# The first tile of step one worked ahead, inside the last tile of step zero

## What was changed

While step zero's last products run, TensorE makes the logits of step one's tile 0 in the chunks 0 to 2, and the last chunk after the last keys. VectorE takes them and ScalarE applies the exponential, still in step zero's block. The three coarse levels of that tile are then done by VectorE, where ScalarE and GpSimd did them; the other tiles' levels stay as they were. The queries of step one's tiles 0 and 1 are loaded in step zero.

```diff
--- before.py
+++ after.py
@@ -89,7 +89,7 @@
 
 
     FIRST_BISECTIONS = (1, 0)
-    LEVELS = [[r + f] + [r + a] * (T - 1) for r, f, a in zip(ROUGH, FIRST_BISECTIONS, ACT_BISECTIONS)]
+    LEVELS = [[r + f if r == 0 else 0] + [r + a] * (T - 1) for r, f, a in zip(ROUGH, FIRST_BISECTIONS, ACT_BISECTIONS)]
 
     def levels_before(q, t):
 
@@ -694,6 +694,7 @@
                 eng.wait_ge(S(name), per * i.n + more)
 
         z_sb = xk_sb[:, :]
+        nxt = Idx(0, 0, T, 6)
 
         with nc.Block() as block:
 
@@ -707,7 +708,12 @@
                             .then_inc(S2("at_loaded")[j.slot], 16)
                     for ahead in ((2, 3) if i.static and i.t == -2 else (3,)):
                         m = i + ahead
-                        if m.inside(T):
+                        if first and T <= m.t < T + 2:
+                            after(sp, "negmax", m + -1)
+                            sp.wait_ge(S("qo_stored"), 16 * 2)
+                            for h in range(2):
+                                sp.dma_start(qs[m.slot][h * DA:(h + 1) * DA, :], q_d[1, m.t - T]).then_inc(S2("q_loaded")[m.slot], 16)
+                        if m.inside(T) and (first or m.t >= 2):
                             after(sp, "negmax", m + -1)
                             for h in range(2):
                                 sp.dma_start(qs[m.slot][h * DA:(h + 1) * DA, :], q_d[s, dyn(m)]).then_inc(S2("q_loaded")[m.slot], 16)
@@ -928,7 +934,8 @@
                             sums(j, n)
                     if not first:
                         if m.inside(T):
-                            exponentials(m)
+                            if m.t > 0:
+                                exponentials(m)
                             for n in range(0, 2):
                                 sums(m, n)
                         if j.inside(T):
@@ -943,6 +950,8 @@
                     if j.inside(T):
                         for n in STEPS[NT + 1]:
                             sums(j, n)
+                    if first and i.t == T + 1:
+                        exponentials(nxt)
                     if m.inside(T):
                         if first:
                             exponentials(m)
@@ -1257,13 +1266,36 @@
                             nc.vector.scalar_tensor_tensor(out=yall[:, t, :], in0=yall[:, t, :], scalar=ly[:, t, :], in1=x1_in[:, t, :],
                                                            op0=ALU.mult, op1=ALU.add).then_inc(sem("out_done"), 1)
 
+                def coarse_search(j):
+
+                    ch = Chain(dve, "step_coarse")
+                    p, t, lim = pb[j.third][:, 0:WSUB], rough_t[j.third], over[j.third][:, 5:6]
+                    dve.wait_ge(S("exp"), j.n + 1)
+                    nc.vector.tensor_scalar(targets[j.third][:, :], mass[j.third][:, 0:1], NUCLEUS, None, ALU.mult)
+                    ch.link(nc.vector.tensor_scalar(lim, mass[j.third][:, 0:1], (1.0 - NUCLEUS) * WSUB / N, None, ALU.mult))
+                    for e in range(ROUGH[1]):
+                        up, down = math.exp(MOVES[1][e]), math.exp(-MOVES[1][e])
+                        to = t[:, e + 1:e + 2] if e < ROUGH[1] - 1 else thr[j.third][:, 2:3]
+                        ch.link(nc.vector.scalar_tensor_tensor(out=below[:, 0:WSUB], in0=p, scalar=t[:, e:e + 1], in1=p,
+                                                               op0=ALU.is_lt, op1=ALU.mult, accum_out=below_sum[:, :]))
+                        ch.link(nc.vector.tensor_scalar(factor[:, :], below_sum[:, :], lim, up - down, ALU.is_le, ALU.mult))
+                        ch.link(nc.vector.scalar_tensor_tensor(out=to, in0=factor[:, :], scalar=down, in1=t[:, e:e + 1],
+                                                               op0=ALU.add, op1=ALU.mult))
+                    dve.sem_inc(S("p_ready"), 1)
+
                 def body(i):
                     if i.inside(T):
                         settle(i, search(i))
                     else:
-                        take_logits(i + 2, 0, NL)
+                        if first or i.t > -2:
+                            take_logits(i + 2, 0, NL)
                         spread(i + -1)
                         add_z(i + -2)
+                        if first and i.t == T:
+                            take_logits(nxt, 0, 3)
+                        if first and i.t == T + 1:
+                            take_logits(nxt, 3, NL)
+                            coarse_search(nxt)
                     if not first and i.static and i.t == T - 1:
                         for u in range(2):
                             dve.wait_ge(S2("y_done")[u], T - 1)
@@ -1294,6 +1326,20 @@
                             nc.tensor.matmul(pt_ps[c % 2][:, h * CW:h * CW + w], qs[j.slot][r, :], keys[r, s * HW + c0:s * HW + c0 + w],
                                              start=True, stop=True).then_inc(S("logits_psum"), 1)
 
+                def logits_ahead(c):
+
+                    last, (c0, w) = Idx(0, T - 1, 0, 6), LCH[c]
+                    pe.wait_ge(S2("q_loaded")[nxt.slot], 32 * (nxt.use + 1))
+                    pe.wait_ge(S("qk_done"), T if c == len(LCH) - 1 else T - 1)
+                    pe.wait_ge(S("logits_free"), NL * T + max(0, c - 1))
+                    if c < 2:
+                        sl, use = last.ring(NT, NT - 2 + c)
+                        pe.wait_ge(S2("pt")[sl], use + 1)
+                    for h in range(2):
+                        r = slice(h * DA, (h + 1) * DA)
+                        nc.tensor.matmul(pt_ps[c % 2][:, h * CW:h * CW + w], qs[nxt.slot][r, :], keys[r, HW + c0:HW + c0 + w],
+                                         start=True, stop=True).then_inc(S("logits_psum"), 1)
+
                 def count_flags(i, n):
 
                     pe.wait_ge(S("unsettled"), LOOKS * i.n + n + 1)
@@ -1340,8 +1386,12 @@
                                 transposes(c + 1)
                             if c >= 2 and m.inside(T):
                                 logits(m, c - 2, c - 1)
+                            if first and i.t == T and c >= 2:
+                                logits_ahead(c - 2)
                             product(c)
-                    if m.inside(T):
+                    if first and i.t == T:
+                        logits_ahead(2)
+                    if m.inside(T) and (first or m.t > 0):
                         logits(m, 2 if k.inside(T) else 0, len(LCH))
                     if k.inside(T):
                         pe.wait_ge(S2("xfb")[k.slot], 2 * (k.use + 1))
@@ -1388,6 +1438,8 @@
                                                             start=(c == 0), stop=(c == KD - 1))
                         last.then_inc(S("z_psum"), 1)
                 step_sweep(pe, body)
+                if first:
+                    logits_ahead(len(LCH) - 1)
 
     diffusion_step(0)
     diffusion_step(1)
```

## What the kernel has to compute

```python
h = relu(layernorm(x)); x = x + (adj != 0) @ (h @ W + b) / deg        # first layer
h = relu(layernorm(x))                                                 # X of the second layer, N = 3327, D = 256
Z = 0
for s in range(2):                                                     # the two diffusion steps
    logits = (Xa @ W1) @ W2 @ (Xa @ W3).T                              # N x N
    # per row: keep the largest softmax entries until their sum reaches 0.9, renormalise
    A = nucleus_softmax(logits, 0.9)
    Xf, Xb, Xa = Rf @ Xf, Rb @ Xb, A @ Xa
    Z = Z + Xf @ U1[s] + Xb @ U2[s] + Xa @ U3[s]
out = x + layernorm(X + Z) * gamma + beta
```

## Baseline

| what | value |
| --- | --- |
| median of 3 runs | 2332.01 us |
| profiled execution, its own time | 2333.33 us |
| its span | 2331.6 us |
| TensorE, busy | 1941.1 us (83%) |
| VectorE, busy | 1935.2 us (83%) |
| ScalarE, busy | 1690.1 us (72%) |
| GpSimd, busy | 803.0 us (34%) |
| mean granted TensorE clock | 0.952 of full speed |

### Profiler output for the unedited kernel

How to read it: one execution, slowest core, us unless ns; L and a number is a source line. 1 busy time by engine, 2 the same in 40 slices (tenths; PEclk the granted TensorE clock), 3 DMA queues, 4 the chain that set the end, 5 groups by cost and what they waited for, 6 DMA issues and landing times. The chain is left out here.

```text
span 2331.6 us, 32861 instructions
## 1 busy us (share of the span) xinstructions
PE 1941.1 (83%) x10002; PEld 1254.8 (54%) x10002; DVE 1935.2 (83%) x6082; ACT 1690.1 (72%) x1754; POOL 803.0 (34%) x1386
## 2 busy tenths in 40 slices
PE   2999853999999999999883788898898988888883
PEld 1555421666666666666661555555565656555652
DVE  6777666888888888888747799999999999999985
ACT  4434236788888888888825888888888898889830
POOL 2000042244444444444424333333343434343403
PEclk9999976999999999999996899999999999999997
DMA  6777321111111111101115001010101010101023
GB/s 224 283 283 287 132 84 37 42 52 38 42 52 52 52 50 51 52 33 48 49 53 200 19 21 42 21 42 21 42 21 42 21 42 21 42 21 41 20 67 133
DMA packets 65725, 167.61 MB, mean 72 GB/s; under 512 B 7037, under 2 KB 45307, under 8 KB 61947
## 3 DMA queue, kind: packets, MB, share of 16 engines
q1 hardware_dynamic: 65530, 165.43, 20.4%
HBM read 117.95 MB, written 47.45 MB: 71 GB/s over the span
## 5 line engine op out<-in xcount | busy, mean ns | idle before, releaser
L1329 PE MATMUL banks<-xa,pt 128*128 128x256 f32 x2704 | 636.2, 387 | 41.4 <-ACT pt L906 41.4
L1329 PEld LDWEIGHTS banks<-xa,pt 128*128 128x128 f32 x2704 | 500.3, 191 | 184.4 <-issue 69.8
L882 ACT ACTIVATE junk_a<-pb_all,minus_t 128x3327 f16<-128x3327 f32 x151 | 464.2, 3074 | 167.2 <-POOLq L811 164.7
L1373 PE MATMUL banks<-region,at 128*128 128x512 f16 x2028 | 471.3, 394 | 0.0
L887 ACT ACTIVATE junk_a<-pb_all,minus_t 128x3327 f16<-128x3327 f32 x151 | 463.6, 3070 | 2.6
L796 POOL TENSOR_SCALAR over<-over,points 128x1 f32<-128x1 f32 x151 | 136.4, 904 | 769.4 <-ACT junk_a L887 769.3
L1373 PEld LDWEIGHTS banks<-region,at 128*128 128x128 f16 x2028 | 204.5, 101 | 247.0 <-issue 33.9
L1294 PE MATMUL banks<-keys,qs 64*128 64x512 f32 (+1 forms) x832 | 205.4, 584 | 114.7 <-DVE pb_all L1183 52.8
L906 ACT ACTIVATE pt<-banks 128x896 f32<-128x896 f32 x208 | 173.3, 861 | 108.0 <-PE banks L1321 108.0
L1183 DVE TENSOR_SCALAR_CACHE_REDUCE pb_all<-banks 128x1024 f32<-128x1024 f32 x260 | 209.1, 848 | 25.9 <-PE banks L1294 22.7
L1052 DVE MAX8 junk_v<-below 128x8 f32<-128x208 f32 (+1 forms) x624 | 222.2, 429 | 2.2
(11 more groups left out here) (218 smaller groups left out, 2843.0 us busy)
## 6 DMA issues: line engine op xcount, KB each, us to landing
at<-adjT_d SPq DMA_DIRECT2D x52, 832.0 KB, 4.8
region<-in_adj_dram SPq DMA_DIRECT2D x25, 1663.5 KB, 7.9
adjT_d<-at SPq DMA_DIRECT2D x26, 832.0 KB, 3.9
fb_d<-fb_sb SPq DMA_DIRECT2D x26, 256.0 KB, 2.0
region<-fb_d SPq DMA_DIRECT2D x2, 3328.0 KB, 16.5
y_d<-y_sb SPq DMA_DIRECT2D x50, 128.0 KB, 1.9
x_d<-pb_all SPq DMA_DIRECT2D x1, 3328.0 KB, 10.4
qs<-q_d SPq DMA_DIRECT2D x104, 32.0 KB, 4.1
```

The lines of the kernel that those rows point to most:

```text
L882: nc.scalar.activation(junk_a[:, 0:w], pb[u][:, 0:w], ACT.Relu, scale=sign, bias=t, accum_out=over[u][:, 0:1])\
L1329: last = nc.tensor.matmul(bank[4][:, 0:D], pt[sl][:, t * P:(t + 1) * P], xa[:, t0 + t, :], start=(t0 + t == 0), stop=(t0 + t == T - 1))
L1373: last = nc.tensor.matmul(bank[5][:, :], at[i.slot][:, t, :], mov, start=(n == 0 and t == 0), stop=(n == PARTS - 1 and t == T - 1))
```

## Expected

One serial chain at the step boundary bounds the kernel: tile 1's exponential 4.7 us and tile 0's search 6.4 us earlier, taken as 5.5 us and kept by later tiles, giving 2326.5 us, between 2322.5 and 2331.0.

## Measured

The edit hardly moved the run time (-0.45%).

The changed kernel takes 2322.92 us (median of 6 runs, 2320.14 to 2324.55) against 2332.41 us of the kernel before in the same comparison (6 runs, 2331.26 to 2335.74). The ratio is 0.9955 with a 95% interval of 0.9942 to 0.9967: it is 9.5 us faster by the medians, 10.5 us by the ratio. The profiled execution's span fell from 2331.6 to 2321.5 us. The time fell by more than was forecast.

The account below looks back on a forecast made before the run.

Parts of the forecast that it names:

- The sum up to the boundary: Step zero's tail: last keys near 1216, exponential ends near 1221, coarse levels 4.8 us, VectorE leaves step zero near 1226.
- later tiles should keep that shift: Step one after tile 1: the 5.5 us gain stays to the end, since all three engines are nearly full.
- the two shifts at tile 1: Step one's start: tile 1's exponential 4.7 us earlier and tile 0's search 6.4, both near 1233.5; taken as 5.5.
- ScalarE's chain: Tile 1's search waited 3.25 us for its thresholds, so ScalarE's smaller gain (4.7 us) counts there.
- The strongest rival, the late loads: Step one's loads start some 10 us later, end about 1266, delay GpSimd's first adjacency tile: about 2336 us.

## Afterwards

### Why the prediction named the right boundary and missed the size

The forecast was 2326.5 us, 5.5 faster, in a range of 2322.5 to 2331.0. Measured were 9.5 us by the medians and 10.5 by the ratio (0.9955, interval 0.9942 to 0.9967); taken from the 2332.0 us that the forecast started from, the ratio gives some 2321.5 us, 1 us below the range.

**The sum up to the boundary held.** It made step zero's tail 3.7 us longer, for the logits worked ahead; from the last residual sum but one to the last it was 21.62 instead of 17.61 us, 4.0 more. It had 1.5 us from the last keys to tile 0's maximum (measured 1.5), 4.8 us for the three coarse levels on VectorE (1218.36 to 1223.29, 4.9), and the boundary behind the last of them. For the way from the start of tile 1's logits to its exponential it allowed 7.4 us, with a cold start, and 6.6 us passed; the granted clock was 0.51 of full speed, the lower level, from 1222 to 1227 us. Tile 1's exponential was to come 4.7 us earlier and tile 0's search 6.4; counted from the last exponential of step zero they came 5.6 and 7.5 us earlier.

**The step that failed is "later tiles should keep that shift", with 5.5 us for it.** Of the two shifts at tile 1 the forecast made one of 5.5 us, and carried it unchanged to the end. Measured at ScalarE's exponentials the shift grew from 5.6 us at tile 1 to 7.5 at tile 2 and 10.4 at tile 3. The forecast said that GpSimd's small operations stretch beside VectorE's long passes, but used it only to set a shift between the two. It treated the relay over tile 1's levels, in which ScalarE sums and GpSimd works out the next point, as a block that only moves. The relay gets shorter as well: from tile 1's exponential to tile 2's 39.44 us instead of 41.33. In each level four or five operations of GpSimd, some 0.27 us each, stand between two sums of ScalarE, and where one meets a full-row pass of VectorE it takes up to 3.7 us. In that stretch of the kernel before, five operations of GpSimd are stretched, 14.96 us in all (the first in part beside ScalarE's own sums, where it costs less); three of them, with the pass that covers the second:

```profile
1244.08 3.70 DVE L1000 SCALAR_TENSOR_TENSOR below<-pb_all,points 128x3327 f32<-128x3327 f32 x1
...
1241.41 2.26 POOL L782 TENSOR_SCALAR target<-points 128x1 f32<-128x1 f32 x1 [1.67 <-ACT pb_all L864]
...
1244.41 3.50 POOL L799 TENSOR_SCALAR over<-over 128x1 f32<-128x1 f32 x1
...
1248.42 3.66 POOL L806 TENSOR_SCALAR rough_t<-over,rough_t 128x1 f32<-128x1 f32 x1
```

In the kernel after they are four, 11.13 us in all; the first three:

```profile
1236.10 2.23 POOL L802 TENSOR_SCALAR over<-over,rough_t 128x1 f32<-128x1 f32 x1 [1.72 <-ACT junk_a L893]
...
1238.81 3.72 POOL L810 TENSOR_SCALAR over<-over 128x1 f32<-128x1 f32 x1
...
1245.28 3.18 POOL L802 TENSOR_SCALAR over<-over,rough_t 128x1 f32<-128x1 f32 x1 [2.37 <-ACT junk_a L893]
```

What differs is the order: before, tile 0's search began 1.74 us behind tile 1's exponential, because ScalarE went from tile 0's third level straight to that exponential while GpSimd was still working out the point; with the levels on VectorE the search no longer follows that relay. The kernel with the work ahead but the levels still on ScalarE and GpSimd kept the 1.74 us, the five stretched operations and a relay of 41.36 us. Here the Trainium skill helps to read the rows: "SBUF — State Buffer", section "SBUF: two separate sides", says that VectorE and GpSimd share one pair of ports as an exclusive lock: of a VectorE operation with two SBUF inputs and a GpSimd operation that reads SBUF, the one that starts first has the pair for its whole instruction. The trace of the kernel before agrees: beside VectorE's two-input passes the operations take up to 3.74 us, and beside its one-input take from PSUM at 1272.08 one takes 0.29.

**Main cause.** The gain comes from taking tile 0's three coarse levels off ScalarE and GpSimd. Done alone, with nothing worked ahead, this took 2322.25 us, 9.9 us less than the kernel before (interval of the ratio 0.9938 to 0.9971), as much as the whole change. In step one's first tiles the pace is that of ScalarE and GpSimd: in the kernel before tile 1's exponential could have started at 1230.3, when its maximum was there, and stood 7.9 us behind tile 0's levels. With the levels alone on VectorE it starts 8.0 us earlier, and tile 1's own relay is 2.2 us shorter, 39.13 us. The work ahead in step zero, alone, gives 6.5 us (2325.65): tile 1's exponential comes 7.7 us earlier, but the relay keeps its length. On top of the levels the work ahead adds nothing that can be measured. In the full change it lengthens step zero's tail by 4.0 us, and the levels hold all engines for another 4.9. Holding the boundary is not the whole reason: with the work ahead and the levels begun behind the boundary, tile 1's exponential came 100.03 us behind step zero's last, still later than the 98.72 us with nothing worked ahead, and the kernel took 2326.16 us. The forecast priced the two halves as one sum. It did say that ScalarE's chain counts, but didn't ask what each half of the change does for it.

Over the nine changed kernels that were timed, the shift of tile 2's exponential in the trace (counted from step zero's last) is within 1.2 us of the gain of the medians in seven, 10.2 and 9.9 us with the levels alone, 7.7 and 6.5 with the work ahead alone. In the full change it is 7.5 for 9.5, and with the levels begun behind the boundary 8.6 for 6.0. So most of the gain is made by tile 2's exponential; one trace and the medians differ by up to 2.6 us.

**The strongest rival, the late loads, cost nothing that was measured.** The forecast saw the heavy traffic end at about 1266 us and eat the gain. It ended near 1261 instead of 1255. GpSimd waited 5.30 us for the first adjacency tile, until 1260.67, but ScalarE's sums, its next work, came only at 1261.7. VectorE waited 4.63 us for the logits of tile 2, whose queries stood behind the loads:

```profile
1263.31 1.23 DVE L1192 TENSOR_SCALAR_CACHE_REDUCE pb_all<-banks 128x1024 f32<-128x1024 f32 x1 [4.63 <-PE banks L1326]
```

With these queries loaded first the wait was gone and the kernel took 2325.18 us, no better; with VectorE then held back by small fills for about as long as it had waited, 2324.94 us. And with the levels begun behind the boundary, which cut GpSimd's wait for the load from 5.30 to 1.16 us, it took 2326.16 us.

**What stays open.** From tile 2's to tile 3's exponential the profiled execution gained another 3.0 us. Holding VectorE back by about 4.8 us in the kernel before, and nothing else, shortened this interval from 40.56 to 37.43 us: it is the order in which passes and small operations meet. Yet that kernel's median was 2332.68 us against 2332.21 before. So these 3 us are no proven part of the 9.5. On the other hand the full change and the levels alone, with 37.6 and 38.1 us there, took 2322.9 and 2322.3 us, while the levels behind the boundary and the work ahead alone, with 41.1 and 42.4 us, took 2326.2 and 2325.7; the order may have a part in that. Against it stands the kernel with the queries first and VectorE held back: 37.9 us there, and 2324.9 us. The 5.6 and 1.9 us ahead of tile 2 make 7.5 of the 9.5; the remaining 2 us are not settled, and step zero differs by up to 3.7 us between the profiled executions before any edit acts (its tile 3's exponential from 2.8 us earlier to 0.9 later than in the kernel before).

### What to carry to other kernels

When a change has two halves that unlock the same wait, price each alone: here the half that frees the engine with ready work waiting for it (ScalarE) gave all of the gain, 9.9 us, and working ahead across a boundary gave 6.5 us alone and nothing on top. A relay through GpSimd's small operations isn't a block that only moves: where it runs beside VectorE's long two-input passes, count how many of its operations they cover before and after, at up to 3.7 us each. And a shorter stretch in the trace, or a wait taken away, isn't yet time at the end: a stretch made 3.1 us shorter and a 4.63 us wait removed lowered no median.

### What the runs showed of the hardware

TensorE's granted clock differs between executions of the same instructions by enough to matter at this scale. In step zero, before any difference between the kernels, the stretch from tile 2's to tile 3's exponential took 39.10 us in one trace and 36.58 in another, with the granted clock at 0.74 and 0.92 from 403 to 411 us; in the last tile the same 14 records of products took 3.29 us at 1.00 and 5.73 us where the mean was 0.72 to 0.85, between the two levels of 1.2 and 2.4 GHz. In both traces of the last tile the engine had waited some 2 us (2.32 and 2.01) in front of the transposes. A difference of 2 us between two single traces therefore says nothing, unless it is located in front of or behind such a stretch.

Fills of one element are cheap on VectorE: in the kernel before 76 took 2.1 us and 170 took 4.8 us (1265.25 to 1270.03), 28 ns each, though the profile writes 0.06 us for a single one; in the changed kernel 170 took 5.1 us. A delay made of them must be measured, not multiplied out of that row.
